# An FFN, attention and FFN kernel: scores and running sums on VectorE, U by z in pairs of 64 rows, three work banks

### What does this kernel compute?

```python
# B, T, D = 8, 1024, 256; hidden 1024, rank 16
def attn(x, W1, b1, w2, b2, Wc, bc):
    h = tanh(einsum('btd,ed->bte', x, W1) + b1)
    s = (einsum('btd,od->bto', h, w2) + b2)[..., 0]
    e = exp(s - max(s, axis=1, keepdims=True))
    ctx = cumsum(e[..., None] * x, axis=1) / cumsum(e, axis=1)[..., None]
    return tanh(einsum('btk,dk->btd', concatenate((ctx, x), axis=2), Wc) + bc)

def ffn(x, fast_b, w_fc, w_proj, u, v, gate):
    h = bitlinear(x, w_fc) + gate * (x @ v.T @ fast_b.T @ u.T)
    r = maximum(h, 0.0)
    return bitlinear(r * r, w_proj)      # bitlinear: ternary weights and a scale per row

x = x + 0.5 * ffn(layernorm(x))
x = x + attn(layernorm(x))
x = x + 0.5 * ffn(layernorm(x))
```

### What does the change do?

Tokens are laid out so that a partition holds 8 consecutive ones (chunk c is the c-th token of each partition). A running sum over a partition's own 8 tokens is then an addition of chunks, done on VectorE with the weighting by e; one product with a strict triangular matrix per batch gives what the partitions before hold. GpSimd adds that offset. The scores are products with w2 summed along the row on VectorE, and the hidden layer is computed with tokens on partitions. The low-rank product uses 64 rows: the factors are repeated twice instead of four times, and the U products of an even and an odd tile stand next to each other, on the lower and the upper 64 rows. The work banks are three, "down" comes three tiles after "up", and the slots of all steps are other ones.

```diff
-LAG = 2
-UP, SQUARE, DOWN = 0.0, 0.3, 0.6
+LAG = 3
+UP, DOWN = 0.0, 0.6
+RELU, SQUARE, RELU_ODD, SQUARE_ODD = 1.0, 1.3, 0.2, 0.65
...
-        step.bank, step.before = take("item") % 2, uses[-2]
+        step.bank, step.before = take("item") % BANKS, uses[-BANKS]
...
 # tensor engine, "up"
-                        if s.j == 0:
-                            wait(pe, zl_done, s.group + 1)
-                        nc.tensor.matmul(work[s.bank][:, :], U[:, cols], zt[n][:, :], start=False, stop=True)\
-                            .then_inc(up_done, 1)
+                        if s.j % 2:
+                            if s.j == 1:
+                                wait(pe, zl_done, s.group + 1)
+                            for m, there in enumerate((s.mate, s.bank)):
+                                rows, tile_cols = slice(m * P // 2, (m + 1) * P // 2), (s.j - 1 + m) * P
+                                nc.tensor.matmul(work[there][:, :], U[rows, tile_cols:tile_cols + P],
+                                                 zt[n][rows, :], start=False, stop=True).then_inc(up_done, 1)
...
 # tensor engine, "hidden"
-                        products = [(w, t, k) for k in range(KT) for w, t in ((W1h, xnTh), (W1h, xnTl), (W1l, xnTh))]
-                        for w, t, k in products:
-                            last = nc.tensor.matmul(work[s.bank][:, :], w[:, k, rows], t[:, k, cols], ...)
+                        products = [(t, w, k) for k in range(KT) for t, w in ((xnTh, W1h), (xnTh, W1l), (xnTl, W1h))]
+                        for c in range(2):
+                            chunk = s.half * GC + 2 * s.e + c
+                            for t, w, k in products:
+                                last = nc.tensor.matmul(work[s.bank][:, c * D:(c + 1) * D],
+                                                        t[:, k, chunk * P:(chunk + 1) * P], w[:, k, :], ...)
...
-                    elif s.name == "score":
-                        for c in range(GC):
-                            for k in range(KT):
-                                last = nc.tensor.matmul(work[s.bank][:, c:c + 1], hT[:, k, c * P:(c + 1) * P],
-                                                        w2c[:, k:k + 1], ...)
...
-                    elif s.name == "sum":
-                        for half in (yh, yl):
-                            last = nc.tensor.matmul(sum_bank[:, 0:NY], tri[:, :], half[:, s.c, :], ...)
-                    elif s.name == "carry":
-                        for half in (yh, yl):
-                            nc.tensor.matmul(sum_bank[:, 0:NY], rest[:, :], half[:, s.c, :], ...)
+                    elif s.name == "total":
+                        wait(pe, yl_done, s.batch + 1)
+                        claim(pe, s.before)
+                        nc.tensor.matmul(work[s.bank][:, 0:NY], tri[:, :], yh[:, :], start=True, stop=False)
+                        nc.tensor.matmul(work[s.bank][:, 0:NY], tri[:, :], yl[:, :], start=False, stop=True)\
+                            .then_inc(total_done, 1)
...
 # scalar engine
-                        nc.scalar.activation(yh[:, s.c, 0:D], mix_bank[:, 0:D], ACT.Copy,
-                                             scale=e[:, s.c:s.c + 1]).then_inc(yh_done, 1)
...
 # vector engine
+                    elif s.name == "hidden":
+                        nc.vector.tensor_tensor(hid[:, 2 * s.e:2 * s.e + 2, :], work[s.bank][:, :]..., b1b..., ALU.add)
+                    elif s.name == "score":
+                        for c in range(GC):
+                            last = nc.vector.scalar_tensor_tensor(hid[:, c, :], hid[:, c, :], 1.0, w2b[:, :],
+                                                                  ALU.mult, ALU.mult, accum_out=here)
...
                     elif s.name == "mix":
-                        nc.vector.scalar_tensor_tensor(yl[:, c, 0:D], mix_bank[:, 0:D], e[:, c:c + 1],
-                                                       yh[:, c, 0:D].bitcast(F32), ALU.mult, ALU.subtract)
+                        nc.vector.scalar_tensor_tensor(Y[:, c, :], mix_bank[:, 0:D], weight, Y[:, c - 1, :],
+                                                       ALU.mult, ALU.add).then_inc(y_done, 1)
...
-                        nc.vector.reciprocal(rden[:, :], sum_bank[:, D:D + 1]).then_inc(rden_done, 1)
+                        nc.vector.reciprocal(rden[:, :], den[:, :]).then_inc(rden_done, 1)   # "spread", per batch
...
 # gpsimd
+                    elif s.name == "base":
+                        here = Y[:, s.c:s.c + 2, :]
+                        nc.gpsimd.tensor_tensor(here, here, offset[:, 0:D]..., ALU.add).then_inc(based, 1)
```

More of the change, by code:

```diff
@@ L21 @@
 NY = D + 2
+PAD = 4
+BANKS = 3
+PAIRS = CH // 2
 XN = 5
-LAG = 2
-UP, SQUARE, DOWN = 0.0, 0.3, 0.6
+LAG = 3
+UP, DOWN = 0.0, 0.6
+RELU, SQUARE, RELU_ODD, SQUARE_ODD = 1.0, 1.3, 0.2, 0.65
 SLOTS = {
     "first": {
[36 rows of a table removed]
[36 rows of a table added]
         19.7: [("stats", "B", 0, 1)],
[2 rows of a table removed]
         20.7: [("turn", "A", 1, 1)],
[15 rows of a table removed]
[26 rows of a table added]
     },
     "full": {
[45 rows of a table removed]
+        -4.9: [("stats", "B", 1, 0)],
+        -2.9: [("stats", "A", 2, 1)],
+        -1.3: [("norm", "B", 1, 0)],
+        -0.9: [("turn", "B", 1, 0)],
+        1.4: [("norm", "A", 2, 1), ("hidden", "B", 1, 0, 0)],
+        1.7: [("hidden", "B", 1, 0, 1)],
+        3.1: [("stats", "B", 1, 1)],
+        3.4: [("score", "B", 1, 0), ("turn", "A", 2, 1)],
+        4.4: [("norm", "B", 1, 1)],
+        6.1: [("turn", "B", 1, 1)],
+        6.4: [("z", "A", 2, 1)],
+        6.7: [("stats", "D", 0, 0)],
+        7.7: [("hidden", "B", 1, 1, 0)],
+        8.1: [("hidden", "B", 1, 1, 1)],
+        8.4: [("score", "B", 1, 1)],
+        8.7: [("peak", "B", 1, 0), ("load", "A", 3, 0)],
+        9.4: [("load", "A", 3, 1)],
+        10.4: [("norm", "D", 0, 0)],
+        11.4: [("crest", "B", 1, 0), ("exp", "C", 1, 0), ("mix", "C", 1, 0)],
+        12.7: [("stats", "D", 0, 1), ("turn", "D", 0, 0)],
+        14.7: [("stats", "A", 3, 0)],
+        15.1: [("z", "D", 0, 0)],
+        15.4: [("mix", "C", 1, 1)],
+        15.7: [("norm", "D", 0, 1)],
+        17.7: [("turn", "D", 0, 1), ("mix", "C", 1, 2)],
+        18.7: [("add", "A", 2, 0)],
+        19.1: [("mix", "C", 1, 3)],
+        20.1: [("mix", "C", 1, 4)],
+        21.4: [("z", "D", 0, 1), ("mix", "C", 1, 5)],
+        22.7: [("norm", "A", 3, 0)],
+        23.1: [("add", "A", 2, 1)],
+        23.4: [("turn", "A", 3, 0)],
+        23.7: [("mix", "C", 1, 6)],
+        25.4: [("mix", "C", 1, 7)],
+        26.4: [("total", "C", 1, 0)],
+        26.7: [("spread", "C", 1, 0)],
+        27.1: [("base", "C", 1, 0), ("pool", "C", 1, 0), ("base", "C", 1, 1)],
+        27.4: [("add", "D", 0, 0)],
+        29.4: [("base", "C", 1, 2)],
+        31.1: [("pool", "C", 1, 1), ("z", "A", 3, 0)],
+        34.1: [("pool", "C", 1, 2)],
+        38.7: [("add", "D", 0, 1)],
+        40.7: [("base", "C", 1, 3)],
+        43.4: [("pool", "C", 1, 3)],
@@ L135 @@
     },
     "last": {
[95 rows of a table removed]
+        -4.9: [("stats", "B", 1, 0)],
+        -3.6: [("stats", "A", 2, 1)],
+        -2.3: [("norm", "B", 1, 0)],
+        -0.6: [("turn", "B", 1, 0)],
+        1.7: [("norm", "A", 2, 1), ("hidden", "B", 1, 0, 0)],
+        2.4: [("hidden", "B", 1, 0, 1), ("stats", "B", 1, 1)],
+        2.7: [("turn", "A", 2, 1)],
+        4.1: [("norm", "B", 1, 1)],
+        4.4: [("score", "B", 1, 0)],
+        4.7: [("z", "A", 2, 1)],
+        5.1: [("stats", "D", 0, 0)],
+        5.4: [("turn", "B", 1, 1)],
@@ new lines @@
+        7.7: [("hidden", "B", 1, 1, 0)],
+        8.1: [("hidden", "B", 1, 1, 1)],
+        8.4: [("score", "B", 1, 1)],
+        9.1: [("peak", "B", 1, 0)],
+        10.4: [("norm", "D", 0, 0)],
+        10.7: [("add", "A", 2, 0), ("crest", "B", 1, 0)],
+        11.1: [("exp", "C", 1, 0)],
+        11.4: [("mix", "C", 1, 0)],
+        13.1: [("stats", "B", 2, 0)],
+        14.1: [("mix", "C", 1, 1), ("turn", "D", 0, 0)],
+        14.7: [("norm", "B", 2, 0)],
+        15.1: [("mix", "C", 1, 2)],
@@ new lines @@
+        15.4: [("z", "D", 0, 0)],
+        16.7: [("stats", "D", 0, 1)],
+        17.1: [("mix", "C", 1, 3)],
+        17.4: [("turn", "B", 2, 0)],
+        17.7: [("mix", "C", 1, 4)],
+        18.7: [("norm", "D", 0, 1)],
+        19.4: [("hidden", "B", 2, 0, 0)],
+        19.7: [("mix", "C", 1, 5), ("turn", "D", 0, 1)],
+        20.4: [("add", "A", 2, 1)],
+        21.1: [("stats", "B", 2, 1)],
+        21.4: [("hidden", "B", 2, 0, 1), ("mix", "C", 1, 6), ("z", "D", 0, 1), ("mix", "C", 1, 7)],
@@ new lines @@
+        22.4: [("total", "C", 1, 0)],
+        22.7: [("norm", "B", 2, 1), ("score", "B", 2, 0), ("spread", "C", 1, 0), ("turn", "B", 2, 1)],
+        23.1: [("base", "C", 1, 0), ("pool", "C", 1, 0)],
+        24.7: [("base", "C", 1, 1)],
+        25.4: [("pool", "C", 1, 1), ("hidden", "B", 2, 1, 0)],
+        26.4: [("base", "C", 1, 2)],
```

(230 more changed lines are left out.)

145 lines of the change are left out of this document (75 added, 70 removed), and 255 rows, old and new, of the table SLOTS.

### Where does the old version spend its time?

How to read it: one execution, slowest core, us unless ns; L and a number is a source line. 1 busy time by engine, 2 the same in 40 slices (tenths; PEclk the granted TensorE clock), 3 DMA queues, 4 the chain that set the end, 5 groups by cost and what they waited for, 6 DMA issues and landing times.

```text
span 861.2 us, 14211 instructions
## 1 busy us (share of the span) xinstructions
PE 824.7 (96%) x4988; PEld 721.2 (84%) x4988; DVE 580.3 (67%) x1302; ACT 641.6 (74%) x1163; POOL 243.2 (28%) x329
## 2 busy tenths in 40 slices
PE   3989999999999999999999999999999999899986
PEld 3878888888888898888888888888888787688775
DVE  6567576775677666775767756776677747746764
ACT  6878776887768876788768877688777864865773
POOL 1033222331242322423133312433222403322222
PEclk9999999999999999999999999999999999999998
DMA  7200000001010011001010010100100000000001
GB/s 222 75 21 1 2 1 1 2 1 50 1 49 1 1 51 39 12 1 41 10 50 1 2 49 1 50 1 2 50 25 1 1 1 25 1 25 25 1 25 49
DMA packets 21158, 20.77 MB, mean 24 GB/s; under 512 B 2768, under 2 KB 20576, under 8 KB 21088
## 3 DMA queue, kind: packets, MB, share of 16 engines
q1 hardware_dynamic: 20560, 19.36, 7.2%
q10 hardware_dynamic: 528, 0.52, 0.2%
HBM read 11.49 MB, written 8.39 MB: 23 GB/s over the span
## 4 chain that ended last, share of the span: by engine, by line
PE 71%; DVE 12%; ACT 8%; issue 5%; DMA 2%; POOL 2%; SPq 0%; DVEq 0%; POOLq 0%; ACTq 0%
PE bank L980 20%; PE bank L965 20%; PE bank L1025 7%; PE bank L1000 5%; PE bank L969 5%; PE bank L943 4%; PE bank L955 3%; PE bank L1009 3%; DVE bn L815 3%; ACT r L679 2%; DVE r2l L846 2%; DVE sq L840 2%; PE bank L1035 1%; ACT xn L660 1%; DVE proj_in L898 1%
## 5 line engine op out<-in xcount | busy, mean ns | idle before, releaser
L846 DVE TENSOR_TENSOR r2l<-sq,r2h 128x512 fp32r<-128x512 f32 x256 | 186.5, 730 | 127.4 <-ACT sq L689 113.3
L980 PE MATMUL bank<-projT,r2h 128*128 128x256 f32 x1024 | 254.5, 283 | 6.6 <-DVE ffn L857 5.0
L980 PE MATMUL bank<-projT,r2l 128*128 128x256 f32 x1024 | 249.8, 279 | 0.0
L679 ACT ACTIVATE r<-bank,fc_scale 128x512 f32<-128x512 f32 x256 | 174.6, 682 | 92.5 <-PE bank L969 88.9
L980 PEld LDWEIGHTS bank<-projT,r2h 128*128 128x128 f32 x1024 | 192.9, 188 | 17.5 <-DVE r2l L846 9.9
L965 PE MATMUL bank<-xh,fcT 128*128 128x512 f32 x512 | 204.9, 400 | 0.7 <-ACT r L679 0.5
L965 PE MATMUL bank<-xl,fcT 128*128 128x512 f32 x512 | 200.6, 392 | 0.0
L980 PEld LDWEIGHTS bank<-projT,r2l 128*128 128x128 f32 x1024 | 192.8, 188 | 7.1
L684 ACT ACTIVATE r2h<-r 128x512 fp32r<-128x512 f32 x256 | 161.9, 633 | 23.5 <-PE bank L980 0.4
L618 POOL TENSOR_TENSOR X<-X,proj_in 128x256 f32<-128x256 f32 x64 | 50.7, 792 | 248.6 <-ACT proj_in L715 248.6
L840 DVE TENSOR_TENSOR sq<-r 128x512 f32<-128x512 f32 x128 | 90.4, 706 | 34.2 <-ACT r L679 33.5
(11 more groups left out here) (116 smaller groups left out, 1168.5 us busy)
## 6 DMA issues: line engine op xcount, KB each, us to landing
X<-in_L_attn_x_dram SPq DMA_DIRECT2D x16, 512.0 KB, 5.0
out_dram<-X SPq DMA_DIRECT2D x16, 512.0 KB, 3.2
proj_in<-in_L_ffn_w_proj_dram SPq DMA_DIRECT2D x1, 1024.0 KB, 8.1
fc_in<-in_L_ffn_w_fc_dram ACTq DMA_DIRECT2D x1, 512.0 KB, 5.5
fc_in<-in_L_ffn_w_fc_dram SPq DMA_DIRECT2D x1, 512.0 KB, 4.8
X<-in_L_attn_Wc_dram SPq DMA_DIRECT2D x1, 512.0 KB, 3.8
W_in<-in_L_attn_W_dram SPq DMA_DIRECT2D x1, 256.0 KB, 6.9
bcb<-in_L_attn_bc_dram SPq DMA_DIRECT2D x1, 128.0 KB, 5.9
```

The lines of the kernel that those rows point to most:

```text
L679: nc.scalar.activation(r[t % 2][:, :], work[s.bank][:, :], ACT.Relu, scale=fc_scale[:, s.j:s.j + 1]).then_inc(relu_done, 1)
L846: nc.vector.tensor_tensor(r2l[t % 4][:, :], sq[t % 2][:, :], r2h[t % 4][:, :].bitcast(F32), ALU.subtract)\
L980: last = nc.tensor.matmul(acc[c // 2][:, (c % 2) * D:(c % 2 + 1) * D], half[t % 4][:, c * P:(c + 1) * P], projT[:, s.j, :], start=(s.j == ...
```

### How long did it take before?

| of the profiled execution | before |
|---|---|
| its own time, us | 863.19 |
| its span, us | 861.2 |
| mean granted clock of TensorE | 0.995 |
| TensorE matmuls busy, us (share), count | 824.7 (96%), 4988 |
| VectorE busy, us (share), count | 580.3 (67%), 1302 |
| ScalarE busy, us (share), count | 641.6 (74%), 1163 |
| GpSimd busy, us (share), count | 243.2 (28%), 329 |
| VectorE: r2l, 128x512, mean ns, count | 730, 256 |
| VectorE: xl from PSUM, 128x512, mean ns, count | 684, 64 |
| VectorE: pre (scalar_tensor_tensor), 128x256, mean ns, count | 484, 64 |
| VectorE: reciprocal of one column, mean ns, count | 161, 64 |
| ScalarE: scaled copy to yh, 128x256, mean ns, count | 463, 64 |
| ScalarE: tanh of the gate, 128x256, mean ns, count | 413, 64 |
| chain of waits: TensorE, VectorE, ScalarE | 71%, 12%, 8% |

### Did it help?

New time over old: 0.9739, so faster.

The changed kernel takes 839.78 us (median; 839.67 to 841.06). The kernel before, on the same chip, takes 862.75 us. The ratio is 0.9739, with a 95% interval of 0.9727 to 0.9751: faster by 23 us, where 73 us were forecast. The time lies outside the forecast range.

A forecast was written before the change was run, and what follows sets the result against it. TensorE was taken to bound the kernel: 27.4 + 26 + 22 - 1 = 74 us leave its stream, 862.9 - 74 = 789, plus 1 us of new waits gives 790 us, range 773 to 812.

The forecast's parts named there:

- That TensorE bounds the kernel: Middle stretch before the change: TensorE busy 199.84 of 200 us, VectorE 138.87, ScalarE 154.74; both stay under TensorE afterwards.
- The scores: 27.4 us saved: Sixteen one-column matmuls per half, 1.71 us, leave TensorE in sixteen halves for products and running sums on VectorE: 27.4 us.
- the cumulative sums: 26 us saved: Of 240 matmuls against tri and rest, 28 us on TensorE, sixteen remain, 2 us; so 26 us go.
- the hidden layer: 1 us lost: Hidden layer on TensorE: the same columns in twice as many matmuls, plus 1 us.
- The pairs: 22 us saved: U by z, 256 matmuls, 59 us: 64-row pairs streaming at once save 29, or 22 after 0.05 us per pair.
- One microsecond of new waits: TensorE waiting on VectorE and ScalarE, which have less slack: 1 us added, the third bank counted on against more.
- the forecast 630: VectorE's busy time after bias additions and dot products are gained and small reciprocals lost: about 630 us, 80% of the span.
- forecast (612): ScalarE's busy time after losing the 64 scaled copies: near 612 us, 78% of the new span.
- The strongest way to the other side: Pairs fail to overlap, held banks bunch ReLUs, TensorE waits 0.6 us per pair: 887 us; chance of slower 0.04.

### Why was the prediction wrong?

**The main cause of the measured outcome.** The change made the kernel 23 us faster, 862.75 to 839.78. It took 53 us of matmuls away from TensorE, which bounds the kernel, and gave 30 of them back: 22 us in the pairs of 64-row products, whose change of rows at both ends costs more than their overlap saves, and about 8 us in new stalls. With the low-rank products on all 128 rows, in the same places, the kernel took 826.84 us. The forecast of 790 us, 73 less than before, failed at the pairs: they were to save 22 us and cost 22.

**That TensorE bounds the kernel** was right. It was busy for 199.84 of 200 us in the middle before and is for 194.51 now. But after the change it waits more: VectorE works 162.5 us of the same 200.

**The scores: 27.4 us saved, the cumulative sums: 26 us saved, the hidden layer: 1 us lost.** The first two were right. With every matmul counted at its plain distance to the next start, TensorE's stream shrank from 801.7 to 748.5 us, by 53.2; the scores' one-column products had taken 27.5 us of the stream, which leaves 26 for the cumulative sums. The hidden layer's columns, in twice as many products, take 46.7 us now and took 46.5 before, so the 1 us did not appear.

**The pairs: 22 us saved. This step failed, with its sign.** The step was: half of the 59 us of the low-rank products (U by z) goes, since two of 64 rows run at once, and each of 128 pairs pays 0.05 us for entering and leaving. The half was right: the two members start 3 ns apart, and with both put on the same 64 rows the kernel took 861.8 us, 22 more. What was wrong is the price of the borders. From the last plain product into the pair it takes 0.33 us instead of 0.23. The pair itself lasts 0.43 instead of 0.23. The product behind it holds its successor back by 0.11. Together a pair takes 0.63 us of the stream, where two plain products take 0.46. That is 0.17 us too much in each of 128 pairs, 22 us: the borders cost 0.40 us a pair, against 0.23 saved by the overlap; I had put them at 0.05. With both products on all 128 rows, in the same places, the kernel took 826.84 us, 13 less than as changed.

The weight loads show where the 0.40 us are. In a plain stream of 512-column products a load starts 0.23 us ahead of its product. The pair's loads start together with the pair, and the load behind the pair starts together with its own product. About 0.10 and 0.09 us pass before these loads start, and 0.11 us is what each of the two loads then costs in the open. The Trainium skill, "TensorEngine Tiling (Array Packing)", section "Key Properties", says that a change of the tiling mode drains TensorE; the trace agrees in that no load is pulled ahead across a border, with 0.33 us into the pair and 0.43 us out of it. The Trainium skill, "TensorE: Matmul & The Clock Gate", section "The mechanism", lists for packed tiles that a weight load overlaps a running matmul only when the row groups differ. The run with both products on the same rows does not agree, and the measurement decides: the second load starts 107 ns after the first product, while it runs, and 0.24 us ahead of its own. So two products on the same 64 rows hide the load between them; what stands in the open are the loads at the two changes of rows.

**One microsecond of new waits.** This term was too small: stalls grew by 8 us, and the waits that the profile names by 9 (16.6 to 25.9). The triangular product, which the change makes once per batch, waits 8.1 us in all for the high and low parts of the batch's last running sum, six times, up to 3.1 us. TensorE also waits 7.4 us for r2l, the low part of the squared ReLU, which was 1.4 before. VectorE is busy for 663 us, not for the forecast 630: its squares and differences went from a mean of 706 and 730 ns to 818 and 776, 23 us together, where they meet GpSimd's additions. The new addition is only a part of this. With it cut to 4 of 256 columns the kernel took 834.84 us, 5 less, and the differences came down to 744 ns, but the squares stayed at 816. They meet above all the addition of the FFN's output, which the kernel before has too: 7 of the 128 squares on VectorE met it there and 22 do in the new order of steps. ScalarE, at 609 us, is where it was forecast (612).

**What comes back when TensorE gets faster.** Putting the U products on 128 rows, which takes the pairs' 22 us away, brought 13, not 22. The prediction had no term for this. The waits that the profile names grew by only 1.3 us (25.9 to 27.2); 1.5 us are matmuls at the 1.2 GHz level, 10.2 us of it against 6.8; about 5 us are longer distances at the U products themselves, whose cause stays open. With the GpSimd addition cut as well, the kernel took 817.8 us, 9 less, but part of this is a higher granted clock (0.993 to 0.997 against 0.991 to 0.995): by an estimate that takes (1 - clock) times the span off each execution the cut is worth 6 us, and 7 without the step to 128 rows. With the addition cut, the step to 128 rows adds 0.8 us of named waits instead of 1.3. So it is not shown that the addition eats what the step to 128 rows should have given. The reverse was seen too: with 30 us more in the stream (both products of the pair on the same rows) the time rose by 22, and the named waits fell from 25.9 to 19.3 us.

**The strongest way to the other side** was named as pairs that do not overlap together with ReLUs that come in bursts. Neither happened. They overlap, and TensorE's waits for a ReLU are 3.0 us in all, against 1.4 before. With each U product behind its own tile, on 128 rows, the kernel took 827.58 us, the same as with 128 rows in pairs. That alone would not prove held banks free, as TensorE then waits 10.7 us for the low-rank factor instead of 0.4, and less for other things.

**The sum.** 790 us were forecast. Pairs at plus 22 instead of minus 22 are 44 us, stalls at 8 instead of 1 are 7: 841 against 839.78 measured. So these two terms, the first above all, are what the forecast had wrong.

### What carries over to other kernels?

Two half-array products that run at once save one stream of their columns, but only what is left after both borders, where the weight loads stand in the open: here 0.23 us saved and 0.4 us paid per pair, because a pair stood alone between 128-row products. Before such a change, look at how many half-array products can stand in a row, and price both borders: the 0.40 us of here are about two weight loads of 0.19. And do not count on every microsecond that leaves the bound engine's stream: here 13 of 22 us arrived. Before you give a difference of a few microseconds a cause, put the granted clocks of the executions side by side: here 9 us measured between two kernels were about 6 at a like clock.

### What did the runs show of the hardware?

A weight load takes 0.19 us and is hidden in a stream of 128-row products, at 0.23 us a product of 512 columns and 0.117 us a product of 256. At a change between 128-row and 64-row products it is not: the load starts together with its product, 0.32 to 0.33 us after the start of a 512-column product before, and behind a change the next product comes 0.34 us later instead of 0.23. Between two 64-row products on the same rows it is hidden again (342 ns between the starts, of which 107 are the first one's own load). Two 64-row products on different rows start 3 ns apart, loads and all, and leave after 429 ns.

VectorE's instructions with two inputs in SBUF take about twice their time while GpSimd adds 512 columns. From the kernel after, VectorE and then GpSimd in the same moments (start, duration):

```profile
180.43 1.52 DVE L883 TENSOR_TENSOR r2l<-sq,r2h 128x512 fp32r<-128x512 f32 x1
182.06 1.58 DVE L877 TENSOR_TENSOR sq<-r 128x512 f32<-128x512 f32 x1
183.75 0.69 DVE L883 TENSOR_TENSOR r2l<-sq,r2h 128x512 fp32r<-128x512 f32 x1
```

```profile
180.11 2.98 POOL L632 TENSOR_TENSOR X<-X,ffn 128x512 f32<-128x512 f32 x2
```

The r2l under the additions takes 1.52 us and the one behind them 0.69. Over the whole kernel after, the 30 r2l that share more than 0.4 us with an addition of 512 columns take 1.58 us in the median, and the 219 that share none 0.69. VectorE's instructions of the same size with one input in PSUM are not stretched: 0.68 us with such an addition beside them (27 of ffn) and without. The Trainium skill, "SBUF — State Buffer", section "Summary: rules for kernel authors", says that when VectorE has two SBUF inputs and GpSimd reads SBUF, the second to issue waits until the first has finished. The trace shows the stretching; it does not show the order in which they hold each other up.
